# A gated attention and mixture kernel: stage borders, vector work and engine orders rearranged

**Trace summary.** One profiled execution on the slowest core, in us unless ns is written; L12 is line 12 of the kernel. 1 busy time (PEld: TensorE's weight loads), 2 busy tenths in 40 slices (PEclk: granted clock), 3 DMA queues, 4 the chain that ended last, 5 costly groups with the idle time before them and its releaser, 6 DMA issues. The chain is left out here.

```text
span 1321.8 us, 21371 instructions
## 1 busy us (share of the span) xinstructions
PE 1028.3 (78%) x7198; PEld 558.9 (42%) x7199; DVE 738.3 (56%) x1345; ACT 609.5 (46%) x1028; POOL 596.9 (45%) x591
## 2 busy tenths in 40 slices
PE   4640498888838878889889997998969999999920
PEld 2320243333313444455455544443325556555600
DVE  3899689999936766545664562145712222222225
ACT  1675256656625877567675655221102333323300
POOL 1100302322320888678787857610745322465245
PEclk8885799999965888889999998998989999999965
DMA  8212041111139911001000000015584453687248
GB/s 316 125 36 91 29 202 39 55 41 39 38 80 339 389 58 22 9 25 21 2 33 2 1 9 25 2 35 161 196 287 143 145 181 106 206 287 255 81 141 256
DMA packets 87573, 148.98 MB, mean 113 GB/s; under 512 B 23504, under 2 KB 41680, under 8 KB 86608
## 3 DMA queue, kind: packets, MB, share of 16 engines
q1 hardware_dynamic: 69184, 108.35, 23.9%
q10 hardware_dynamic: 13200, 22.95, 5.3%
q0 software_dynamic: 5120, 16.78, 3.9%
HBM read 92.20 MB, written 55.85 MB: 112 GB/s over the span
## 5 line engine op out<-in xcount | busy, mean ns | idle before, releaser
L1503 DVE TENSOR_REDUCE mid_mx<-mid_psM 128x1 f32<-128x512 f32 x256 | 168.6, 685 | 66.4 <-PE mid_psM L940 64.4
L1349 ACT ACTIVATE routed_place<-mid_psS 128x512 f32<-128x512 f32 x256 | 149.6, 602 | 71.5 <-PE mid_psS L949 70.3
L1221 POOL TENSOR_TENSOR routed_place<-routed_place 128x512 bf16<-128x512 f32 x161 | 162.3, 1038 | 0.1
L1768 POOL TENSOR_TENSOR routed_place<-routed_place 128x3840 bf16<-128x3840 f32 x14 | 92.2, 6586 | 150.5 <-DMA routed_place<-in_w2T 150.5
L547 PE MATMUL ffn_psG<-first_wgv,ffn_hqT 128*128 128x512 bf16 x512 | 121.3, 388 | 15.3 <-DVE ffn_u L715 13.7
L940 PE MATMUL mid_psM<-mid_KT,routed_place 96*128 96x512 bf16 x256 | 109.3, 431 | 8.8 <-DVE mid_mx L1503 8.6
L949 PE MATMUL mid_psS<-routed_place,mid_KT 98*128 98x512 bf16 x256 | 104.9, 414 | 2.9 <-ACT routed_place L1349 2.3
L1980 DVE TENSOR_TENSOR moe_hT<-moe_psH,moe_hT 128x256 bf16<-128x256 f32 x40 | 17.0, 424 | 145.7 <-ACT moe_hT L1937 145.7
L1880 PE MATMUL moe_psY<-routed_place,moe_hT 128*128 x360 | 88.6, 390 | 6.1 <-issue 3.5
L963 PE MATMUL mid_psO<-mid_V,routed_place 128*128 128x66 bf16 x1024 | 67.9, 198 | 24.7 <-issue 11.8
L523 POOL TENSOR_TENSOR first_raw<-first_raw 128x1240 bf16<-128x1240 f32 x12 | 30.5, 2541 | 122.6 <-ACT first_raw L629 122.6
(11 more groups left out here) (253 smaller groups left out, 2138.4 us busy)
## 6 DMA issues: line engine op xcount, KB each, us to landing
tokens_sorted<-mid_hT SPq DMA_DIRECT2D x12, 1024.0 KB, 13.6
routed_place<-in_w1T SPq DMA_DIRECT2D x16, 704.0 KB, 5.0
routed_place<-in_w3T SPq DMA_DIRECT2D x16, 704.0 KB, 7.0
routed_xin<-tokens_sorted ACTq DMA_DIRECT2D x40, 256.0 KB, 2.7
experts_out<-moe_y ACTq DMA_DIRECT2D x40, 256.0 KB, 3.6
first_raw<-in_w_gvT SPq DMA_DIRECT2D x4, 2048.0 KB, 15.0
experts_out<-mid_hT SPq DMA_DIRECT2D x8, 1024.0 KB, 13.5
routed_place<-in_w2T SPq DMA_DIRECT2D x16, 512.0 KB, 8.0
```

Of the source, the lines that this page charges most:

```text
L1221: pool.tensor_tensor(E_lo[n % 3][:, c0:c1], E[n % 3][:, c0:c1], E_hi[n % 3][:, c0:c1], ALU.subtract).then_inc(s_elp, 1)
L1349: act.activation(E[n % 3][:, j * CH:(j + 1) * CH], psS[q % 3][:], ACT.Exp, scale=HEAD_SCALE).then_inc(s_e, 1)
L1503: dve.tensor_reduce(mx[:, G % 2, h, i:i + 1], psM[n % 2][:], AX.X, ALU.max, negate=True).then_inc(s_mx, 1)
L1768: eng.tensor_tensor(r.wlo[:, slot, 0:main], r.w[:, slot, 0:main], r.whi[:, slot, 0:main], ALU.subtract).then_inc(r.s_lo, 1)
```

**Timings so far.**

- median of 3 runs: 1318.55 us (1317.03 to 1319.59)
- profiled execution, its own time: 1323.86 us
- span of the profile: 1321.8 us
- TensorE matmul busy: 1028.3 us (78%)
- VectorE busy: 738.3 us (56%)
- ScalarE busy: 609.5 us (46%)
- GpSimd busy: 596.9 us (45%)
- mean granted TensorE clock: 0.897 of full speed

**Reference program.**

```python
x = x + tanh(g_xattn[0]) * similar(layernorm(x), ctx, ...)    # 4 x 512 tokens of 512
x = x + tanh(g_ffn[0])   * quantised_ffn(layernorm(x), ...)
x = x + tanh(g_xattn[1]) * attention(layernorm(x), ctx, ctx, Wc, bc)
x = x + tanh(g_ffn[1])   * mixture(layernorm(x), ...)

def quantised_ffn(x):                     # residual on the normed input
    h = x * rsqrt(mean(x * x) + 1e-5) * w_norm
    value, gate = split(bitlinear(h, w_gv))          # 512 -> 2 x 2048
    return x + bitlinear(value * silu(gate), w_out)  # 2048 -> 512

def bitlinear(x, w):
    s = 127 / max(max(abs(x), -1), 1e-5)
    return (round(x * s) / s) @ ternary(w).T

def attention(q, k, v):  # 16 heads of 32 in 4 groups, 512 keys, then @ Wc.T + bc
    return softmax(q @ k.T / sqrt(32)) @ v @ Wc.T + bc

def mixture(x):          # top 2 of 16 experts of inner size 352, and one shared of 704
    w, e = top_k(softmax(x @ gate_w.T), 2)
    return sum_j(w_j * swiglu(x, w1[e_j], w3[e_j], w2[e_j])) + swiglu(x, sw1, sw3, sw2)
```

**Modification.** The quantised stage leaves one of its two last vector passes out (the gate's factor goes into ScalarE's slope and shift), moves the rounding of h from VectorE to ScalarE, drops two small scalings per tile, rounds u in two halves, and lets GpSimd's split of a piece wait for the third gate product. The statistics of the first batch are gathered before that stage ends. In the middle stage VectorE sets the ones of the keys, GpSimd's memsets come after its first split, the maxima and scores of the first heads are interleaved, and for the first batch the product with the high exponentials is two narrow matmuls in place of one of 66 columns. After the last head three banks serve the transposes, and the orders of units, routing and residuals change. GpSimd, not VectorE, splits the first two experts; experts 2 and 3 are loaded at the start of the mixture block.

```diff
-                pool.wait_ge(s_u, 4 * (i + FIRST + 1))
+                pool.wait_ge(s_u, 4 * (i + FIRST + 1) + 3)
...
+            pool.wait_ge(s_vpe, 2)
+            pool.tensor_tensor(k.rstd0[:], k.vpe0[:], k.mhalf[:, 0:TB], ALU.pow).then_inc(s_rstd, 1)
...
-                pe.wait_ge(s_uq, s + 1)
                 if not first:
                     pe.wait_ge(s_uT, 2 * s)
                 for j in range(HC):
+                    if j % 8 == 0:
+                        pe.wait_ge(s_uq, 2 * s + 1 + j // 8)
                     last = nc.tensor.transpose(psU[:, j, :], uq[:, q, j * P:(j + 1) * P], k.identb[:])
...
-                act.activation(res[:, q, :], k.X[:, s, :], ACT.Identity, scale=rstd[:, t], bias=mrstd[:, t]).then_inc(s_res, 1)
+                act.activation(res[:, q, :], k.X[:, s, :], ACT.Identity, scale=slope[:, t], bias=shift[:, t]).then_inc(s_res, 1)
...
-                act.activation(u[:, q, :], u[:, q, :], ACT.Identity, scale=sc2[:, q:q + 1],
-                               bias=k.round[:, 0:1]).then_inc(s_mag, 1)
+                for half in (slice(0, HID // 2), slice(HID // 2, HID)):
+                    act.activation(u[:, q, half], u[:, q, half], ACT.Identity, scale=sc2[:, q:q + 1],
+                                   bias=k.round[:, 0:1]).then_inc(s_mag, 1)
+
+            def round_h(s, q):
+                act.wait_ge(s_hs, s + 1)
+                act.activation(hw[:, q, :], hw[:, q, :], ACT.Identity, scale=sc[:, q:q + 1],
+                               bias=k.round[:, 0:1]).then_inc(s_hm, 1)
...
-                link(dve.tensor_scalar(sc[:, q:q + 1], sc[:, q:q + 1], QB, None, ALU.mult))
-                link(dve.tensor_scalar(hw[:, q, :], hw[:, q, :], sc[:, q:q + 1], ROUND, ALU.mult, ALU.add))
-
+                scales(link, am, sc, fx, back[:, 0:1], q, s_hs)
+
+            def finish_h(s, q):
+                dve.wait_ge(s_hm, s + 1)
...
-                dve.tensor_scalar(uq[:, q, :], u[:, q, :], ROUND, None, ALU.subtract).then_inc(s_uq, 1)
+                for n, half in enumerate((slice(0, HID // 2), slice(HID // 2, HID))):
+                    dve.wait_ge(s_mag, 2 * s + 1 + n)
+                    dve.tensor_scalar(uq[:, q, half], u[:, q, half], ROUND, None, ALU.subtract).then_inc(s_uq, 1)
...
-                dve.scalar_tensor_tensor(res[:, q, :], psO[:], f2[:, q:q + 1], res[:, q, :], ALU.mult, ALU.add).then_inc(s_o, 1)
-                dve.wait_ge(s_o, s + 1)
-                dve.scalar_tensor_tensor(k.X[:, s, :], res[:, q, :], k.gates[:, 2:3], k.X[:, s, :],
-                                         ALU.mult, ALU.add).then_inc(s_x, 1)
+                dve.scalar_tensor_tensor(k.X[:, s, :], psO[:], f2[:, q:q + 1], res[:, q, :], ALU.mult, ALU.add).then_inc(s_x, 1)
...
+            for t in range(TB):
+                last = dve.bn_aggr(k.mv[:, t, :], k.st[:, t, :])
+            link(last)
+            dve.tensor_scalar(k.vpe0[:], k.mv[:, 0:TB, 1], LN_EPS, None, ALU.add).then_inc(s_vpe, 1)
...
-                    nc.tensor.matmul(psO[:, i * VW:(i + 1) * VW], E_hi[n % 3][:, j * S + i * P:j * S + (i + 1) * P],
-                                     V[b % 2][:, j, g, :], start=(j == 0), stop=False)
+                    e = E_hi[n % 3][:, j * S + i * P:j * S + (i + 1) * P]
+                    if b:
+                        nc.tensor.matmul(psO[:, i * VW:(i + 1) * VW], e, V[b % 2][:, j, g, :], start=(j == 0), stop=False)
+                    else:
+                        nc.tensor.matmul(psO[:, i * VW:i * VW + HD + 1], e, V[0][:, j, g, 0:HD + 1], start=(j == 0), stop=False)
+                        nc.tensor.matmul(psO[:, i * VW:i * VW + HD], e, V[0][:, j, g, HD + 2:VW], start=False, stop=False)
...
-            pe.wait_ge(s_one, 4)
             turn_q(0, 0)
-            turn_q(0, 1)
-            for h in range(HPG):
+            for h in range(2):
                 for i in range(TB):
                     maximum(0, h, i)
-                if 1 <= h <= 2:
-                    turn_q(1, h - 1)
+            turn_q(0, 1)
+            for i in range(TB):
+                maximum(0, 2, i)
             turn_max(0, 0)
+            for i in range(TB):
+                maximum(0, 3, i)
+                scores(0, i)
+            turn_q(1, 0)
             turn_max(0, 1)
+            turn_q(1, 1)
             for h in range(HPG):
                 for i in range(TB):
                     maximum(1, h, i)
-                    if h < 2:
-                        scores(h, i)
-                if h >= 2:
-                    turn_q(2, h - 2)
+                    if h == 0:
+                        scores(1, i)
+                if 1 <= h <= 2:
+                    turn_q(2, h - 1)
...
+            unit(last - 1, 0, psW)
             turn_att(last, 0)
-            unit(last - 1, 0, psW)
             turn_att(last, 1)
-            project(last, 0, psS[0])
             turn_att(last, 2)
-            project(last, 1, psS[1])
-            unit(last - 1, 1, psS[2])
+            unit(last - 1, 1, psS[0])
+            project(last, 0, psS[1])
             turn_att(last, 3)
+            project(last, 1, psS[2])
             project(last, 2, psW)
-            unit(last - 1, 2, psS[0])
-            project(last, 3, psS[1])
+            project(last, 3, psS[0])
+            unit(last - 1, 2, psS[1])
             unit(last - 1, 3, psS[2])
+            prep(last, 0)
+            prep(last, 1)
             unit(last - 1, 4, psW)
+            logits(last, 0)
+            prep(last, 2)
+            logits(last, 1)
+            prep(last, 3)
             unit(last - 1, 5, psS[0])
-            prep(last, 0)
+            logits(last, 2)
+            logits(last, 3)
             unit(last - 1, 6, psS[1])
-            logits(last, 0)
-            prep(last, 1)
             unit(last - 1, 7, psS[2])
-            logits(last, 1)
-            prep(last, 2)
             unit(last - 1, 8, psW)
-            logits(last, 2)
-            prep(last, 3)
             unit(last - 1, 9, psS[0])
-            logits(last, 3)
-            unit(last - 1, 10, psS[1])
-            down(last - 1, 0, psS[2])
-            down(last - 1, 1, psW)
-            pe.wait_ge(s_mx, TB * NH)
             pe.wait_ge(s_both, 1)
             nc.tensor.matmul(psR, k.below[:], both, start=True, stop=True)
             nc.tensor.matmul(psC, k.onesb[:], both, start=True, stop=True).then_inc(s_rank, 1)
-            down(last - 1, 2, psS[0])
-            down(last - 1, 3, psS[1])
-            for u in range(UPS + TB):
-                unit(last, u, (psS[2], psW, psS[0], psS[1])[u % 4])
+            unit(last - 1, 10, psS[1])
+            unit(last, 0, psS[2])
+            unit(last, 1, psW)
+            for i in range(TB):
+                down(last - 1, i, (psS[0], psS[1], psS[2], psW)[i])
+            for u in range(2, UPS + TB):
+                unit(last, u, (psS[0], psS[1], psS[2], psW)[(u - 2) % 4])
...
+                if b == B - 1:
+                    sp.wait_ge(s_pv, NH)
+                    for e in range(2):
+                        load_expert(sp, io, r, e, e)
...
-            sp.wait_ge(s_w, len(w_at))
             sp.wait_ge(k.s_zero, 16 * ZEROED)
-            for e in range(2, SLOTS):
-                load_expert(sp, io, r, e, e)
...
+            split_q(0)
             pool.memset(zeros, 0.0).then_inc(s_one, 1)
             pool.wait_ge(s_one, 1)
-            pool.memset(KT[K3:KM, :, :, :], 1.0).then_inc(s_one, 1)
...
+            lower_expert(pool, r, 0, 1, 4)
+            deviation(last)
             hidden_lo(last - 1, 0)
             hidden_lo(last - 1, 1)
-            deviation(last)
...
-            act.wait_ge(s_mr, 1)
...
-            gather_stats(dve, k, Chain(dve, s_mv))
-            dve.tensor_scalar(vpe[:], k.mv[:, :, 1], LN_EPS, None, ALU.add).then_inc(s_vpe, 1)
-            dve.wait_ge(s_rstd, 2)
-            dve.scalar_tensor_tensor(mrstd[:], k.mv[:, :, 0], -1.0, rstd[:], ALU.mult, ALU.mult).then_inc(s_mr, 1)
-            for G in range(AHEAD):
-                for h in range(HPG):
-                    for i in range(TB):
-                        maxima(G, h, i)
-            lower_exps(0)
+            dve.memset(KT[K3:KM, :, :, :], 1.0).then_inc(s_ones, 1)
+            for t in range(TB, NT):
+                stats = dve.bn_aggr(k.mv[:, t, :], k.st[:, t, :])
+            stats.then_inc(s_mv, 1)
+            dve.wait_ge(s_mv, 1)
+            dve.tensor_scalar(vpe[:, TB:], k.mv[:, TB:, 1], LN_EPS, None, ALU.add).then_inc(s_vpe, 1)
+            for h in range(HPG):
+                for i in range(TB):
+                    maxima(0, h, i)
+            for h in range(HPG):
+                if h == 2:
+                    lower_exps(0)
+                for i in range(TB):
+                    maxima(1, h, i)
+            dve.wait_ge(s_rstd, 1)
+            dve.scalar_tensor_tensor(mrstd[:, TB:], k.mv[:, TB:, 0], -1.0, rstd[:, TB:], ALU.mult, ALU.mult).then_inc(s_mr, 1)
...
-            lower_expert(dve, r, 0, 1)
...
```

(146 more changed lines are left out.)

141 lines of the change are left out of this document (75 added, 66 removed).

**Outcome.** Change in run time: -5.2%.

The kernel after the change takes 1250.18 us (median of 4 runs, 1248.39 to 1252.11); the kernel before, timed with it, 1319.07 us. The ratio is 0.9478, 95% interval 0.9455 to 0.9502: 68.9 us less.

The account below looks back on a forecast made before the run. VectorE was taken to pace the quantised stage, busy 191.76 of 214 us, with TensorE binding next. 1318.55 less 25 (quantised stage), 10 (middle stage's entry) and 9 (after the last head) gave about 1275 us, range 1255 to 1297.

Parts of the forecast that it names:

- The heads: Middle stage: later heads are paced by other engines; no separate gain for them in the sum.
- The narrow matmuls: First batch's heads: the extra matmuls cost TensorE some microseconds, about what GpSimd's shorter normalising gives back.
- The quantised stage: VectorE sets the pace; less VectorE work and contention gives 25 us, at most 34 before TensorE binds.
- a chain from the maximum of u to its rounding: Quantised stage: this chain remains, so 25 us is counted where at most 34 could be given back.
- the passes that are taken from VectorE: Quantised stage, per tile: second last pass 751 ns, rounding of h 487 ns, two scalings of some 0.15 us.
- The entry: Middle stage's start: early statistics, memsets behind the first split and interleaved maxima together give 10 us.
- the early statistics: Entry of the middle stage: they take out about 5 us.
- After the last head: TensorE waits on VectorE there; no expert splits on VectorE and early routing give 9 us.
- The border of 7.97 us: After the last head: TensorE's wait at the border, expected to stay.
- these later loads: Experts 2 and 3: a possible cost, with the narrow matmuls, in the slower case of about 1325 us, chance 0.05.

**Why the prediction was wrong, and what was right.**

The kernel went from 1319.07 to 1250.18 us where 1275 was forecast. By the two profiles the gain of 71.5 us is 30.6 in the quantised stage, 7.7 at the entry of the middle stage (with the border ahead of it), 22.3 in the 64 heads, 9.9 from the last head to the mixture and 1.9 in the remainder, less the 0.95 by which the quantised stage began later. The main cause is when GpSimd does work that could wait. It runs its instructions one behind another, and in both loops such work stood in the way of something that TensorE's next product needs. In the quantised stage its long subtraction started just as VectorE and GpSimd were to prepare the next tile. Letting it start earlier in the step, together with the copy on ScalarE that it waits for and with nothing else changed, took the kernel before from 1319.32 to 1295.82 us. In the heads the order of its queue was at fault. Putting only that right took the kernel before from 1319.89 to 1304.8 us. This new order is part of the change, though the diff printed ahead of the measured times leaves it out. Undone in the full change, the first cost 24.2 us and the second, with a move of VectorE's inverses, 19.3 us.

**The heads: counted as no gain, measured 22.3 us.** This is the step that failed. The forecast said that later heads are paced by other engines, and weighed only what was added to and taken from each engine there: the extra narrow matmuls against GpSimd's shorter normalising, about even. It did not ask where in GpSimd's queue the low exponentials of the next head stand, for which the product with V waits. Before, they stood behind the normalising, the query split and the low halves of the hidden units, and one of those waited 4.04 us for ScalarE in the last batch. With the old order put back in the full change the heads took 407.2 us in place of 390.3: 11.1 more in the first batch, 10.0 more in the last, and 4.4 less in the two between. Part of both losses was the clock. Over the first batch's heads the granted clock was a mean of 0.87 of the full 2.4 GHz before and 1.00 after. In the last batch, from 820 to 825 us of the profile before, TensorE was busy for 2.15 us of 5, and from 825 to 830 us the granted clock was 0.50, which is 1.2 GHz; from 781 to 833 us it was 0.87 in the mean, with TensorE busy for 43.44 of 52 us. After the change as many matmuls took 41 us, at a clock of 1.00. What the clock alone cost was not run apart.

**The narrow matmuls: counted as even, worth 8.3 us.** With one product of 66 columns in the first batch again, the kernel took 1258.46 us. Without the new order the same edit moved nothing that shows (1267.82 against 1269.52 us). The matmuls' price was sized about right: two narrow ones start 25 ns apart each where the wide one took 29, so sixteen pairs cost some 0.3 us a head. What was missed is that the work saved beside it, GpSimd's adding step of 0.41 us a head and 0.1 us of ScalarE's read, is worth more than that once the order no longer hides it. With the wide product and the new order GpSimd was busy for 72.67 of the 75.14 us of the first batch's heads, so it set their pace. Without the adding step it was busy for 66.04 of 67.87 us. This points to the adding step, which was not run apart from ScalarE's shorter read.

**The quantised stage: 25 us counted, 30.6 measured.** The limit was named rightly: at most 34 us, since TensorE would then bind, and it is busy for 126.22 of 130 us now. The size was low by 5.6 us, kept back for a chain from the maximum of u to its rounding; a step, one tile's round of the loop, takes 11.99 us now, and TensorE is busy for nearly all of it, so that chain costs next to nothing.

The reason was right for the kernel before: VectorE set the pace, busy for 124.24 of 130 us, and its pass that norms h was long because of GpSimd. That pass started at 302.71 us and ended at 305.57, GpSimd's subtraction beside it at 305.28. The Trainium skill, "SBUF — State Buffer", section "Who interferes with whom", says that VectorE and GpSimd share a pair of SBUF ports, which one instruction holds to its end while the other is blocked, and that the one that issues first gets it. If the subtraction gets it, the pass should end just behind the subtraction, and in this trace it does, 0.29 us behind. The two starts lie only 0.03 us apart, the pass's first, so the trace does not show which issued first. Eleven such passes were some 2.3 us too long each (the forecast's mean of 2625 ns over twelve has a short one among them), 25 us in all, and moving the split alone brought 23.5 us.

What the forecast had wrong here is the share of the passes that are taken from VectorE, for there was a second limit close below the first. With the split put back into the full change the pass stayed at 541 ns in all tiles but one and VectorE had 97.84 us of work in 130, and still the kernel took 1274.33 us and a step 13.86 us, against 14.39 before. The product with the norm's weight stood behind the 2.55 us subtraction on GpSimd, and the next tile's scale behind that product, for which VectorE waited 1.81 us. So less work on VectorE is worth little while the subtraction stands there, and little without it: with the split moved and all passes still there a step took 12.26 us, with them gone 11.99. Moving the subtraction takes both limits away at once. Whether ScalarE's earlier copy would have done it without GpSimd's other wait was not tried.

**The entry: 10 us counted, 7.7 measured.** Up to the first normed queries the early statistics gave 5.3 us, about the 5 that were counted. The first exponentials came another 8.3 us earlier, but 5.9 us of that were given back before the first head's result was read; in that stretch VectorE waited 5.49 us for TensorE's maxima, up to 383.21 us of the trace. No run takes this apart.

**After the last head: 9 us counted, 9.9 measured, for another reason.** The wait of 4.62 us ahead of the last down products, which was to shrink when VectorE no longer split the experts, is still 4.63 us. The border of 7.97 us, which was to stay, fell to 2.01. Before, SyncE was issuing the eight loads of experts 2 and 3 until 984.9 us inside the block whose end all engines wait for; now it issues them in the next block, beside TensorE's first products. The forecast had listed these later loads as a possible cost. This is read from the two timelines; it was not run alone. The rest of the 9.9 us, about 4, fits fewer stalls between 850 us and the border: the wait of 6.59 us ahead of the first down products of the batch before is gone. That too is read from the timelines and not shown by a run.

**What to carry to other kernels.**

For each engine that runs its instructions in order, look for the result that the busiest engine waits for, and ask what stands in front of it in that queue, and when that starts. In the quantised stage an earlier start of the long subtraction was worth 24 us, in the heads a new order in the queue 15 to 19 us, while some 1.5 us of VectorE work a tile, taken away on top of the first, shortened its stage by 5.5 us. Move DMA issues that nothing needs at once out of a block whose end all engines wait for.

**What was not expected of the hardware.**

- Behind the collision of two engines stood a second limit that was nearly as tight. In the kernel before, VectorE's pass took 2.86 us beside GpSimd's subtraction, and a step 14.39 us. With VectorE's work lightened and the collision gone by a slight shift (pass at 311.23 us, subtraction from 311.79) the step was still 13.86 us long, because the product that VectorE waited for came behind the subtraction.
- Eight DMA issues of SyncE took from 978.33 to 984.9 us, 0.4 to 1.9 us each, and while they stood in the block the first product of the next came at 986.26 us.
- A matmul of 33 or 32 columns is hardly shorter than one of 66: in the first batch at full clock those of 66 columns start 29 ns apart in the kernel before, and the narrow ones 25 ns apart after the change.
